# Two mixture-of-experts stages with accumulating scatters: an early token store, weights loaded in mid-stage, shared blocks two places earlier, four tiles normalised on another engine

## The chip, the core and the metric

One core of one Trainium2 chip runs the whole network in one launch. The metric is the device time of one execution in microseconds. Engines are named as in the profile: PE (TensorE), DVE (VectorE), ACT (ScalarE), POOL (GpSimd), SP (SyncE, which only issues DMAs here). `arena`, `tokens`, `blocks`, `shared` are big SBUF tiles, `PS` is PSUM, names that end in `_d` are tensors in HBM.

## What is computed

Two images of 256 channels by 32 x 32 pixels (2048 tokens of 256 channels, float32) pass four residual layers: a deformable convolution, a mixture of experts (called stage 0 here), a gated 7 x 7 convolution, and a second mixture of experts (stage 1). Each of the two stages is, cut down to what matters here:

```python
logits = layernorm(t) @ gate_w                      # 8 experts
top, idx = top_k(logits, 2)                         # two experts for each token
for e in range(8):
    h = act(layernorm(t) @ w1[e])                   # 256 -> 1024
    y = h @ w2[e]                                   # 1024 -> 256
    out = out + weight[:, e] * y
t = t + out
```

After stage 0 the sum is normalised over channels again, as input of the convolution.

## The kernel before

**Blocks.** The 4096 (token, expert) pairs of a stage are sorted by expert into 36 blocks of 128 rows: 31 plain blocks with one expert each, and 5 shared blocks, in which two experts have 64 rows each. `ORDER` (L50) says which block stands at which of the positions p = 0 to 35: a shared block after every six plain ones, so at positions 6, 13, 20, 27 and 34.

**One position.** POOL gathers 128 token rows by an indirect DMA (`gather`, L537) and the 128 routing weights (`weights_of`, L543). PE turns them (`block_in`, L1537), multiplies by the first weights (`up`, L1553; `up_rows`, L1563 and L1565, for a shared block) and, after the next block's `up`, by the second (`down`, L1584 and L1587). DVE scales the result into the one result buffer `yb` (`result`, L1265 in stage 0; L1270 and L1273 in stage 1, which also adds a bias). POOL then adds `yb` to the token rows in HBM by an accumulating indirect DMA (`scatter`, L550). A shared block has two scatters, one for each half, and the second waits until the first has landed, as both may hit the same token. `result(p)` waits until all scatters of position p - 1 have landed, since there is one `yb`; `down(p)` waits until `result(p - 1)` has read PSUM.

**Order on the queues.** POOL works through a loop by hand: at position p it issues `gather(p + 2)`, `weights_of(p + 1)` and `scatter(p - 1)`. SP (`expert_weights`, L383) loads eight experts' weights (2 MB each) into `arena`, waits for all of them and for the routing, copies the first weights of a block within SBUF into one of two buffers (`copies_for`, L391 to L406, 1 MB each), stores the tokens to `tok_d` (L414, and 128 spare rows at L415), loads the convolution's weights `wc` and a bias row (L418, L419, stage 0 only), and goes on with the copies. The scatters may not begin before the tokens are stored (L564). Before the first gather POOL stores the normalised tokens to `th_d` (L527), in stage 1 loads the row of second biases `b2` (L530), stores the routing weights to `w_d` (L532), waits for both stores and for the routing (`routed`, set on DVE at L1242), and issues `gather(0)`.

**End of a stage.** When the last scatter has landed, SP loads the tokens back in four parts (L426). After stage 0 DVE takes statistics of each group of four tiles (`stats_of`, L1086; `scale_of`, L1096 and L1097), ACT takes roots and normalises 16 tiles (`normalise`, L734), PE turns them in eight pairs (`turn_pair`, L1519), and ACT copies the turned pairs out of PSUM (L828). Pair i from 4 on waits for copy i - 4, as four PSUM banks are used in turn. After stage 1 PE turns the tokens and the result is stored.

Of the kernel before, what the change touches and what calls it, by code (L numbers as in the profile page):

```python
# [8 lines left out]
ALU = mybir.AluOpType  # L9
# [4 lines left out]
P = 128  # L14
NIMG, C, H, W = 2, 256, 32, 32
# [33 lines left out]
BIG_RUN = 6  # L49
ORDER = tuple(b for i in range(PAIRED) for b in (*range(i * BIG_RUN, (i + 1) * BIG_RUN), BIGS + i)) + tuple(range(PAIRED * BIG_RUN, BIGS))  # L50

# [34 lines left out]
GT = 4  # L86
# [33 lines left out]
def build(nc, x, consts, wa, row_a, wc, row_c, gates, b1t, ln_cols, b2_row, experts, out):  # L120
    ctx = ExitStack()
    with ctx:
# [206 lines left out]
        def _(sp):  # L329
# [51 lines left out]
            def expert_weights(m):  # L381
                for e in [e for e in range(E) if m == 0 or e != 3]:
                    if m == 1 and e == 0:  # L383
                        sp.wait_ge(s_h2, 4 * NCK)
                    elif m == 1 and e == E - 1:
                        sp.wait_ge(s_wo, NT)
                    sp.dma_start(arena[:, e * EW:(e + 1) * EW], experts[m][e]).then_inc(s_w, 16)
                sp.wait_ge(s_w, 16 * E * (m + 1))
# [21 lines left out]
                if m == 0:  # L410
                    sp.wait_ge(s_tok, NT)
                else:
                    sp.wait_ge(M[1]["resid"], 1)
                sp.dma_start(tok_d[m][0:NTOK, :].rearrange("(p t) c -> p (t c)", p=P), tok).then_inc(s_td, 16)  # L414
                sp.dma_start(tok_d[m][NTOK:, :], tok[:, 0:C]).then_inc(s_td, 16)  # L415
                if m == 0:
                    sp.wait_ge(M[0]["w1cur1"], 16)
                    sp.dma_start(shared[:, 0:WC_N], wc).then_inc(s_wc, 16)  # L418
                    sp.dma_start(shared[:, WC_N:WC_N + C], row_c.partition_broadcast(P)).then_inc(s_wc, 16)  # L419
                for p in range(2, SLOT_BLOCKS):  # L420
                    copies_for(p)

# [182 lines left out]
        def _(act):  # L605
# [215 lines left out]
            for g in range(NG + 1):  # L821
                if g < NG:
                    std_of(g, s_cst, s_cstd, "eps6")
                if g:
                    normalise(tok3, g - 1, s_csc, s_cn)
# [61 lines left out]
        def _(dve):  # L887
# [400 lines left out]
            for g in range(NG + 1):  # L1288
                if g < NG:
                    dve.wait_ge(s_yl[g], 16)  # L1290
                    stats_of(tok3, g, s_cst)
                if g:
                    scale_of(g - 1, s_cstd, s_csc)
            dve.wait_ge(s_wc, 32)
# [95 lines left out]
        def _(pe):  # L1390
# [229 lines left out]
            for i in range(NT // 2):  # L1620
                pe.wait_ge(s_cn, 2 * i // GT + 1)
# [178 lines left out]
```

## Time and profile before

| what | value |
|---|---|
| median of 3 runs | 1136.52 us (1136.0 to 1136.87) |
| the profiled execution | 1135.66 us, span 1133.9 us |
| busy: PE, DVE, ACT, POOL | 944.2, 472.9, 308.6, 427.5 us |
| mean granted clock of TensorE | 0.909 of full speed |
| DMA, mean over the span | 171 GB/s |
| stage 0, first `up` to last scatter landed | 334.46 to 619.71 us |
| stage 1, first `up` to last scatter landed | 822.84 to 1117.02 us |

Times within the run are microseconds from the start of the span. The chain of waits is the work that ended last, followed backwards: what stands in it sets the end. An engine's timeline shows in brackets how long the engine sat idle and what released it. In the windows, DMA share 1.00 means that all 16 DMA engines were busy.

### The profile page before, as it was taken

To read this page: it belongs to the slowest core of one execution; us is meant where nothing else is said; L and a number is where in the kernel's file an instruction comes from. 1 tells how busy PE (TensorE), PEld (TensorE's weight loads), DVE (VectorE), ACT (ScalarE), POOL (GpSimd) and SP (SyncE) were. 2 spreads that over 40 slices of the span, in tenths; PEclk is the share of its full clock that TensorE was granted. 3 is DMA by queue.
4 is the path that set the end of the run, shared out by engine and by line. 5 is a ranking of instruction groups with operands and counts; after the bars stand their busy time and mean duration, and the time that the engine had idled before them with its cause. 6 is when DMAs were issued, how large, how long until landed. Compare 5 with 4: busy or idle time off the path is not lost.

```text
span 1133.9 us, 16532 instructions
## 1 busy us (share of the span) xinstructions
PE 944.2 (83%) x6070; PEld 733.6 (65%) x6070; DVE 472.9 (42%) x795; ACT 308.6 (27%) x782; POOL 427.5 (38%) x343
## 2 busy tenths in 40 slices
PE   7988648998539999999996697895199999999982
PEld 5666446777428898988885332234188879788962
DVE  2944799997750100010010599968701011111011
ACT  2344212210401111111111630004243443334430
POOL 5190049950014454545544410000134454444531
PEclk8977868999859999999998798998589999999997
DMA  3039920001986666666563199848866665656635
GB/s 145 0 57 122 141 43 1 2 1 49 419 359 232 220 187 207 173 220 204 187 199 52 72 291 195 171 137 360 337 234 220 186 201 169 199 169 224 181 103 162
DMA packets 48618, 193.58 MB, mean 171 GB/s; under 512 B 8980, under 2 KB 23220, under 8 KB 34740
## 3 DMA queue, kind: packets, MB, share of 16 engines
q1 hardware_dynamic: 27100, 154.23, 39.5%
q0 software_dynamic: 18512, 30.51, 14.9%
q10 hardware_dynamic: 2928, 7.78, 2.3%
q8 instruction: 51, 0.84, 0.3%
q14 instruction: 27, 0.22, 0.1%
HBM read 67.41 MB, written 25.96 MB: 82 GB/s over the span
## 4 chain that ended last, share of the span: by engine, by line
PE 53%; DMA 20%; DVE 17%; issue 5%; POOL 2%; ACT 2%; DVEq 0%; ACTq 0%; POOLq 0%; SPq 0%
PE PS L1584 13%; DMA tok_d<-blocks,idx_s 12%; PE PS L1553 11%; DVE tokens L1021 7%; PE PS L1665 6%; DMA blocks<-th_d,idx_g 3%; PE PS L1634 2%; PE PS L1478 2%; PE PS L1495 2%; DMA blocks<-w_d,idx_w 2%; PE PS L1563 2%; PE PS L1407 2%; PE PS L1400 2%; POOL tok_d L550 2%; PE PS L1507 1%
## 5 line engine op out<-in xcount | busy, mean ns | idle before, releaser
L1584 PE MATMUL PS<-arena,blocks 128*128 (+1 forms) x1152 | 264.0, 383 | 5.2 <-DVE blocks L1273 4.0
L1553 PEld LDWEIGHTS PS<-blocks,tokens 128*128 128x128 f32 x1984 | 234.2, 195 | 10.6 <-issue 4.5
L1553 PE MATMUL PS<-blocks,tokens 128*128 128x128 f32 x1984 | 237.6, 279 | 3.9 <-ACT blocks L783 1.9
L1584 PEld LDWEIGHTS PS<-arena,blocks 128*128 128x128 f32 (+1 forms) x1152 | 205.8, 184 | 42.5 <-issue 9.2
L550 POOL DMA_INDIRECT tok_d<-blocks,idx_s x82 | 132.4, 1615 | 252.5 <-DVE blocks L1273 119.3
L1495 PE MATMUL PS<-ctab,tokens 128*128 128x128 f32 x800 | 108.2, 286 | 31.7 <-DVE tokens L1021 29.1
L1495 PEld LDWEIGHTS PS<-ctab,tokens 128*128 128x128 f32 x800 | 90.6, 146 | 49.4 <-DVE tokens L1021 49.3
L1265 DVE TENSOR_SCALAR blocks<-PS,blocks 128x256 f32<-128x256 f32 x36 | 17.4, 484 | 251.4 <-PE PS L1584 100.7
L1270 DVE TENSOR_TENSOR blocks<-PS,tokens 128x256 f32<-128x256 f32 (+1 forms) x41 | 17.4, 424 | 250.7 <-DMA tok_d<-blocks,idx_s 133.1
L1021 DVE TENSOR_TENSOR tokens<-arena,PS 128x1024 f32<-128x1024 f32 x100 | 113.4, 1207 | 0.6 <-ACT PS L700 0.6
L798 ACT ACTIVATE blocks<-PS,b_sb 128x128 f32<-128x128 f32 (+1 forms) x328 | 84.1, 384 | 21.1 <-PE PS L1573 20.7
L537 POOL DMA_INDIRECT blocks<-th_d,idx_g x72 | 70.9, 985 | 41.9 <-issue 19.2
L543 POOL DMA_INDIRECT blocks<-w_d,idx_w x72 | 69.0, 959 | 33.2 <-issue 20.4
L527 POOL DMA_DIRECT2D th_d<-tokens x2 | 1.2, 609 | 199.5 <-issue 137.6
L780 ACT ACTIVATE blocks<-PS 128x256 f32<-128x256 f32 x36 | 13.8, 383 | 227.5 <-PE PS L1537 227.5
L783 ACT ACTIVATE blocks<-PS,ln_gb 128x128 f32<-128x128 f32 x72 | 29.0, 453 | 165.3 <-PE PS L1537 161.0
L1320 DVE SCALAR_TENSOR_TENSOR arena<-arena,shared 128x870 f32<-128x870 f32 (+8 forms) x48 | 64.6, 1347 | 1.7
L1665 PE MATMUL PS<-arena,tokens 128*32 128x512 f32 (+1 forms) x448 | 47.6, 584 | 9.6 <-issue 9.6
L1537 PE MATMUL PS<-ctab,blocks 128*128 128x128 f32 x144 | 29.0, 284 | 22.4 <-DMA blocks<-th_d,idx_g 22.3
L793 ACT ACTIVATE blocks<-PS 128x1024 f32<-128x1024 f32 x36 | 36.7, 1019 | 22.3 <-PE PS L1573 19.8
L1665 PEld LDWEIGHTS PS<-arena,tokens 128*32 128x32 f32 x448 | 15.4, 114 | 41.9 <-issue 39.5
L505 POOL TENSOR_TENSOR shared<-shared,arena 128x576 f32<-128x576 f32 x9 | 12.7, 1415 | 71.5 <-DVE blocks L994 70.5
(265 smaller groups left out, 1164.7 us busy)
## 6 DMA issues: line engine op xcount, KB each, us to landing
tokens<-arena SPq DMA_DIRECT2D x77, 1024.0 KB, 4.9
arena<-in_ex SPq DMA_DIRECT2D x16, 2048.0 KB, 21.8
arena<-cpad_d SPq DMA_DIRECT2D x40, 304.0 KB, 10.5
shared<-arena SPq DMA_DIRECT2D x5, 1024.0 KB, 6.9
cpad_d<-arena ACTq DMA_DIRECT2D x6, 722.0 KB, 8.4
th_d<-tokens POOLq DMA_DIRECT2D x2, 2048.0 KB, 15.4
tok_d<-tokens SPq DMA_DIRECT2D x2, 2048.0 KB
tokens<-tok_d SPq DMA_DIRECT2D x8, 512.0 KB, 5.4
```

The source lines that it names most:

```text
L537: nc.gpsimd.indirect_dma_start(out=xd[p % 2], out_offset=None, in_=th_d[m][:, :], in_offset=bass.IndirectOffsetOnAxis(ap=idx_g[:, ORDER[p] ...
L543: nc.gpsimd.indirect_dma_start(out=slot_w[:, ORDER[p]:ORDER[p] + 1], out_offset=None, in_=w_d[m][:, :], in_offset=bass.IndirectOffsetOnAxi ...
L550: nc.gpsimd.indirect_dma_start(out=tok_d[m][:, :], out_offset=bass.IndirectOffsetOnAxis(ap=idx_s[:, column:column + 1], axis=0), in_=yb, i ...
L783: ins = nc.scalar.activation(xT[:, k], PS[:, 0, k * P:(k + 1) * P], ACT.Identity, bias=ln_gb[:, KC + k:KC + k + 1], scale=ln_gb[:, k:k + 1])
L793: ins = nc.scalar.activation(hT[buf].rearrange("p j n -> p (j n)"), h, ACT.Relu)
L798: ins = nc.scalar.activation(hT[buf][:, j, i * n:(i + 1) * n], h[:, j * P + i * n:j * P + (i + 1) * n], ACT.Gelu, bias=b1_sb[:, bass.ds(e ...
L1021: V.tensor_tensor(prodA[n % 4].rearrange("p (a c) -> p a c", c=CG), xi[dx][:, qt * QT + dy:qt * QT + dy + QT, :].rearrange("p t (g c) -> p ...
L1320: V.scalar_tensor_tensor(o, iv[:, y0 + ky - 3:y1 + ky - 3, x0 + kx - 3:x1_ + kx - 3], w, o, ALU.mult, ALU.add).then_inc(s_cv, 1)
L1495: ins = T.matmul(PS[:, RING + k, j * P:(j + 1) * P], prodA[n % 4][:, j * C + k * P:j * C + (k + 1) * P], ident, is_transpose=True, start=( ...
L1553: ins = T.matmul(h[:, j * P:(j + 1) * P], w1cur[p % 2][:, k * HID + j * P:k * HID + (j + 1) * P], xT[:, k], start=(k == 0), stop=(k == KC ...
L1584: ins = T.matmul(PS[0:n, 5, 0:C], hT[p % 2][:, j, 0:n], arena[:, bass.ds(expert * EW + (KC * HID + j * C), C)], start=(j == 0), stop=(j == ...
L1665: ins = T.matmul(PS[g * 32:(g + 1) * 32, n % 2, 0:pairs * W].rearrange("p (y x) -> p y x", y=pairs), diag[o][4 * b + g][:, kx], stack[i % ...
```

## The change

- `ORDER`: shared blocks stand ahead of the plain blocks 4, 10, 16, 22 and 28, so at positions 4, 11, 18, 25 and 32; three plain blocks follow the last one instead of one.
- The token store (both stages) is issued right behind the expert weights, ahead of the waits for the weights and for the routing.
- `wc` and the bias row are loaded behind `copies_for(12)` of stage 0.
- After stage 0 ACT normalises three groups of four tiles; DVE normalises the fourth, and PE's last two pairs wait for that.

```diff
-BIG_RUN = 6
-ORDER = tuple(b for i in range(PAIRED) for b in (*range(i * BIG_RUN, (i + 1) * BIG_RUN), BIGS + i)) + tuple(range(PAIRED * BIG_RUN, BIGS))
+PAIR_BEFORE = (4, 10, 16, 22, 28)
+ORDER = tuple(b for n in range(BIGS) for b in ((BIGS + PAIR_BEFORE.index(n), n) if n in PAIR_BEFORE else (n,)))
...
                     sp.dma_start(arena[:, e * EW:(e + 1) * EW], experts[m][e]).then_inc(s_w, 16)
+                if m == 0:
+                    sp.wait_ge(s_tok, NT)
+                else:
+                    sp.wait_ge(M[1]["resid"], 1)
+                sp.dma_start(tok_d[m][0:NTOK, :].rearrange("(p t) c -> p (t c)", p=P), tok).then_inc(s_td, 16)
+                sp.dma_start(tok_d[m][NTOK:, :], tok[:, 0:C]).then_inc(s_td, 16)
                 sp.wait_ge(s_w, 16 * E * (m + 1))
                 sp.wait_ge(M[m]["routed"], 1)
...
                 for p in range(2):
                     copies_for(p)
-                if m == 0:
-                    sp.wait_ge(s_tok, NT)
-                else:
-                    sp.wait_ge(M[1]["resid"], 1)
-                sp.dma_start(tok_d[m][0:NTOK, :].rearrange("(p t) c -> p (t c)", p=P), tok).then_inc(s_td, 16)
-                sp.dma_start(tok_d[m][NTOK:, :], tok[:, 0:C]).then_inc(s_td, 16)
-                if m == 0:
-                    sp.wait_ge(M[0]["w1cur1"], 16)
-                    sp.dma_start(shared[:, 0:WC_N], wc).then_inc(s_wc, 16)
-                    sp.dma_start(shared[:, WC_N:WC_N + C], row_c.partition_broadcast(P)).then_inc(s_wc, 16)
                 for p in range(2, SLOT_BLOCKS):
                     copies_for(p)
+                    if m == 0 and p == 12:
+                        sp.dma_start(shared[:, 0:WC_N], wc).then_inc(s_wc, 16)
+                        sp.dma_start(shared[:, WC_N:WC_N + C], row_c.partition_broadcast(P)).then_inc(s_wc, 16)
...
-                if g:
+                if 0 < g < NG:
                     normalise(tok3, g - 1, s_csc, s_cn)
...
                     scale_of(g - 1, s_cstd, s_csc)
+            dve.wait_ge(s_csc, NG)
+            for t in tiles_of(NG - 1):
+                ins = V.tensor_scalar(th3[:, t], tok3[:, t], rs16[:, t:t + 1], nb16[:, t:t + 1], ALU.mult, ALU.add)
+            ins.then_inc(s_csc, 1)
...
-                pe.wait_ge(s_cn, 2 * i // GT + 1)
+                if 2 * i // GT < NG - 1:
+                    pe.wait_ge(s_cn, 2 * i // GT + 1)
+                else:
+                    pe.wait_ge(s_csc, NG + 1)
```

SP's queue at the start of stage 0, before (`in_ex` are the expert weights, L398 copies a block's first weights):

```order
L387 DMA arena<-in_ex 128x4096 x7
L393 TENSOR_LOAD btab [waits routed_0,experts_loaded]
...
L398 DMA tokens<-arena 128x2048
...
L398 DMA tokens<-arena 128x2048
L414 DMA tok_d<-tokens 128x4096 [waits tokens_made]
L415 DMA tok_d<-tokens 128x256
L418 DMA shared<-in_wc 128x2393 [waits w1cur1_0]
```

and now:

```order
L387 DMA arena<-in_ex 128x4096 x7
L392 DMA tok_d<-tokens 128x4096 [waits tokens_made]
L393 DMA tok_d<-tokens 128x256
L399 TENSOR_LOAD btab [waits routed_0,experts_loaded]
...
L404 DMA tokens<-arena 128x2048
...
L404 DMA tokens<-arena 128x2048
```

The store has moved ahead of the wait for the routing and of the first two copies, and the load of `wc` has left this place.

POOL's queue at the end of stage 0, before (a wait for `y_stored_0` is the second scatter of a shared block):

```order
L550 DMA tok_d<-blocks,idx_s 2176x256 [waits y_0]
L543 DMA blocks<-w_d,idx_w 128x1 [waits slot_weights_loaded]
L550 DMA tok_d<-blocks,idx_s 2176x256 [waits y_0] x2
L550 DMA tok_d<-blocks,idx_s 2176x256 [waits y_stored_0]
L550 DMA tok_d<-blocks,idx_s 2176x256 [waits y_0]
L575 MEMSET arena 128x6x76
```

and now:

```order
L536 DMA blocks<-th_d,idx_g 128x256 [waits xT_ps_0]
L542 DMA blocks<-w_d,idx_w 128x1 [waits slot_weights_loaded]
L549 DMA tok_d<-blocks,idx_s 2176x256 [waits y_0]
L549 DMA tok_d<-blocks,idx_s 2176x256 [waits y_stored_0]
L542 DMA blocks<-w_d,idx_w 128x1 [waits slot_weights_loaded]
L549 DMA tok_d<-blocks,idx_s 2176x256 [waits y_0] x3
L574 MEMSET arena 128x6x76
```

The second scatter of the last shared block is no longer next to last: three scatters of plain blocks follow it. Stage 1 ends in the same way.

## Rows read from the trace of the kernel before

**Rows 1.** The page, part 4: the chain by line, share of the span

```profile
PE PS L1584 13%; DMA tok_d<-blocks,idx_s 12%; PE PS L1553 11%; DVE tokens L1021 7%; PE PS L1665 6%; DMA blocks<-th_d,idx_g 3%; PE PS L1634 2%; PE PS L1478 2%; PE PS L1495 2%; DMA blocks<-w_d,idx_w 2%; PE PS L1563 2%; PE PS L1407 2%; PE PS L1400 2%; POOL tok_d L550 2%; PE PS L1507 1%
```

**Rows 2.** Chain of waits, end of stage 0: start us, us, what

```profile
607.13 3.85 DMA tok_d<-blocks,idx_s
...
611.24 3.77 DMA tok_d<-blocks,idx_s
...
615.85 3.86 DMA tok_d<-blocks,idx_s
```

**Rows 3.** Chain of waits, end of stage 1

```profile
1104.05 3.73 DMA tok_d<-blocks,idx_s
...
1108.18 1.56 POOL tok_d L550
...
1113.25 3.77 DMA tok_d<-blocks,idx_s
```

**Rows 4.** Chain of waits, stage 0: one `up` and one `down`

```profile
357.47 3.57 PE PS L1553 x32
361.26 3.46 PE PS L1584 x16
```

**Rows 5.** Chain of waits, stage 1: two scatters behind a shared block's

```profile
893.88 5.25 DMA tok_d<-blocks,idx_s
...
900.43 7.81 DMA tok_d<-blocks,idx_s
```

**Rows 6.** Timeline of ACT: start us, us, line, operation, count [idle before, releaser]

```profile
631.87 4.02 ACT L734 ACTIVATE tokens<-tokens,nb,rs 128x256 f32<-128x256 f32 x8
635.79 3.23 ACT L828 ACTIVATE tokens<-PS 128x512 f32<-128x512 f32 x6
...
794.75 7.96 ACT L773 ACTIVATE tokens<-tokens,nb,rs 128x256 f32<-128x256 f32 x16
```

**Rows 7.** Timeline of DVE: the last scale after stage 0, and one scaling within SBUF

```profile
632.20 0.16 DVE L1097 SCALAR_TENSOR_TENSOR nb<-mv,rs 128x4 f32<-128x4 f32 x1
...
1112.62 0.35 DVE L1273 TENSOR_SCALAR blocks<-blocks 128x256 f32<-128x256 f32 x1
```

**Rows 8.** Timeline of PE: the third `up` of stage 0

```profile
349.99 3.81 PE L1553 MATMUL PS<-blocks,tokens 128*128 128x128 f32 x32 [1.04 <-DMA tokens<-arena]
```

**Rows 9.** Timeline of POOL: before the first gather of each stage

```profile
320.31 0.77 POOL L532 DMA_DIRECT2D w_d<-blocks  x1 [14.72 <-DMA th_d<-tokens]
327.83 1.04 POOL L537 DMA_INDIRECT blocks<-th_d,idx_g  x1 [6.75 <-DVE idx_g L1242]
...
809.86 0.58 POOL L530 DMA_DIRECT2D tokens<-in_b_row  x1 [15.51 <-DMA th_d<-tokens]
810.43 0.74 POOL L532 DMA_DIRECT2D w_d<-blocks  x1
815.98 1.04 POOL L537 DMA_INDIRECT blocks<-th_d,idx_g  x1 [4.81 <-DVE idx_g L1242]
```

**Rows 10.** DMA issues, 255 to 360 us: line engine op, KB, us to landing

```profile
w_d<-blocks POOLq DMA_DIRECT2D x1, 16.0 KB, 6.1
```

**Rows 11.** DMA issues, 785 to 830 us

```profile
w_d<-blocks POOLq DMA_DIRECT2D x1, 16.0 KB, 4.7
```

**Rows 12.** Windows: us, busy us (count) of each engine, PE clock, DMA share, GB/s

```profile
324.00:326.00 2.00, 1.14 (x16) 0.97 (x16) 1.83 (x8) 0.00 (x0) 0.00 (x0) 0.50 0.49 205
326.00:328.00 2.00, 0.00 (x0) 0.00 (x0) 1.76 (x11) 0.00 (x0) 0.17 (x1) 0.50 0.00 0
...
808.00:812.00 4.00, 1.14 (x16) 0.97 (x16) 4.00 (x4) 0.00 (x0) 1.31 (x2) 0.50 0.62 205
...
814.00:816.00 2.00, 0.00 (x0) 0.00 (x0) 1.77 (x11) 0.00 (x0) 0.02 (x1) 0.50 0.11 41
```

**Rows 13.** DMA queues, 312 to 318 us: packets, MB, share of 16 engines

```profile
q0 software_dynamic: 79, 1.29, 50.3%
q1 hardware_dynamic: 84, 1.26, 49.1%
```

## Prediction

> **What bounds the kernel now.** I read the page's chain first, then the chain of waits in order of time, at both ends of the expert stages and in their middle, then the timelines and the DMA views at their starts. The chain by line [rows 1] shows two things that the change touches: the matmuls of the expert stages (L1553 and L1584 together 24% of the span) and the landing of the scatters (12%). In the middle of stage 0 PE sets the pace: one plain block costs an `up` of 3.57 and a `down` of 3.46 [rows 4], with 0.22 for a block's two transposes between them (361.26 - 357.47 - 3.57), 7.25 in all. A scatter that lands in 3.8 fits beside that. At a stage's end nothing runs beside it: after the last `down` of a shared block three scatters stand one behind the other [rows 2, 3], and only then may SP load the tokens back.
>
> The sum is made against the profiled execution, 1135.66, which is 0.86 below the median of the runs, 1136.52. I carry the difference over to the median. A difference of 0.2%, 2.3 us, is about what a measurement of this kernel can tell from none.
>
> **Shared blocks two places earlier.** No instruction is added; each gather, copy, scatter and matmul moves with its block on PE, ACT, DVE, POOL and SP. What changes is what is left over when PE has finished. Stage 0, from the issue of the first of the three last scatters at 607.13 to the last landing at 615.85 + 3.86 = 619.71: 12.58 [rows 2]. With three plain blocks at the end, the last PE step but one is followed by only two scatters: 3.85, then from a landing to the next issue 615.85 - (611.24 + 3.77) = 0.84, then 3.86, together 8.55. Gain 4.0. Stage 1 now takes 1113.25 + 3.77 - 1104.05 = 12.97 [rows 3]; after the change 3.73 + 1.30 + 3.77 = 8.80, where 1.30 is landing to issue in stage 1, 900.43 - (893.88 + 5.25) [rows 5]. Gain 4.2.
>
> This needs the shared block's own two scatters and the next one to be over by the time the next-to-last `down` ends. From the end of the shared `down`, PE still does two `up`s, two `down`s and a pair of transposes: 2 x (3.57 + 3.46) + 0.22 = 14.3 [rows 4]. A result and its issue take about as long as from landing to issue, so the scatters need in stage 0 0.84 + 3.85 + 0.26 + 3.77 + 0.84 + 3.86 = 13.4 [rows 2], in time. In stage 1 they need 1.30 + 3.73 + 0.40 + 3.77 + 1.30 + 3.77 = 14.3 [rows 3, 5], where 0.40 is from the first landing to the second issue, and DVE adds the bias to a shared block's halves one after the other, which takes some tenths more: I take 0.5 late. No first-weight copy and no gather is left then, so I take the undisturbed landing of rows 2 and 3. Terms: **-4.0** and 4.2 - 0.5, **-3.7**. Bound below: with the loaded landings of rows 5 (5.25, 7.81) in that place, the gain falls to about 2 each.
>
> **Four tiles on DVE.** ACT normalises groups 3 and 4 in one go, eight tiles in 4.02 [rows 6], and its copies of the turned pairs start only at 635.79, straight behind. PE's fifth pair waits for the first copy, so the copies are on the path. Without four tiles they start 2.0 earlier. DVE has its last scale at 632.36 and needs four scalings of about 0.35, 1.4, to 633.8 [rows 7]; PE comes to the seventh pair only behind the third copy, at about 633.8 + 3 x 3.23 / 6 = 635.4. So DVE's work is covered; if it were not, it would cost at most those 1.4. Everything behind moves along. Term: **-2.0**.
>
> **Start of stage 0.** Now the third `up` waits 1.04 for its weights [rows 8], since their copy is queued behind the token store and `wc`. Both leave that place, so this wait goes; next in line is PE itself. In exchange the store (2.1 MB and 0.13 MB) runs at once behind the expert weights on SP's queue. The engines together move 2.55 MB in 6 us, 0.425 MB per us [rows 13], so the store takes 5.2. The weights end about 325 (share 0.49 from 324 to 326, then 0.00) [rows 12], so the store ends about 330.2, over the time at which the first gather is issued, 327.83 [rows 9]. Its issue is held by the routing now; the store of routing weights landed at 320.31 + 6.1 = 326.4 [rows 9, 10], 0.6 before the routing at 327.0. With the engines busy beyond 325 it may land later: bounds 0, and 3.2 if it lands only when the store has ended and the gather follows at once. I take 1.0, nearer to zero, because most of its time already lies beside full engines. Together with the 1.04: **0.0**, between -1.0 and +2.2.
>
> **Start of stage 1.** The store's wait, `resid`, is over when ACT has done its 16 tiles, 794.75 + 7.96 = 802.7 [rows 6], so the store is queued behind the weights and starts as they end, about 810. There POOL loads `b2` (1 MB) and behind it, on the same queue, stores the routing weights, which land at 810.43 + 4.7 = 815.1 [rows 9, 11], 0.1 before the routing; `gather(0)` goes out at 815.98. The slack is gone. Idle DMA time from 808 to 816 is 0.38 x 4 + 0.89 x 2 = 3.3 [rows 12]; the store needs 5.2. Where two queues have work they share the engines evenly, 1.29 and 1.26 MB [rows 13], so `b2` runs at half speed until the store is through. `b2` alone takes 1.05 / 0.425 = 2.5, so it ends up to 2.5 later, and the routing weights, `gather(0)` and the first `up` with it. The copies of first weights, issued at the same time as now, come behind the store's rest, which by the same count is gone by about 818, before the gather lands. Bounds 0 and 3.3; I take **+2.0**, near the even share. No wait in stage 1 goes in return: PE does not wait for the third block's weights there.
>
> The Trainium skill has a rule on this (DMA: Bandwidth & Descriptors, Queues, rings and completion order): each DMA engine goes round between the rings that have work, packet by packet, a packet being about 9 to 17 descriptors. Rows 13 agree with it for two long streams. For the tiny store of routing weights it speaks against my 1.0 at stage 0, as it would wait one turn and not the rest of the token store; by the rule the sum would be up to 1.0 lower, and the third rival below would be all but shut out.
>
> **`wc` in mid-stage.** 1.36 MB at the rate above is 3.2 of engine time, behind the copies for position 12, where a second copy for the shared block at 11 is queued too. Its users come 200 us later. The next block's copy has a `down` and two further steps of slack. Bounds 0 and the 1.04 that the same load costs now [rows 8]; I take **+0.3**.
>
> Sum: -4.0 - 3.7 - 2.0 + 0.0 + 2.0 + 0.3 = -7.4. The profiled execution would be 1128.3, the median **1129.1**.
>
> **Rivals.**
> 1. *The store hides.* Both starts have idle engines (none busy from 326 to 328, share 0.11 from 814 to 816 [rows 12]); if the routing weights still land in time, the terms are -1.0 and 0, the sum -10.4, the time 1126.1. Against it: 0.1 of slack in stage 1. Chance 0.28.
> 2. *The ends give half.* If the shared block's scatters at position 32 land as in rows 5, the last three blocks turn scatter-bound and the ends give 2 each: sum -3.7, time 1132.8. For it: 5.25 and 7.81 right behind a shared block. Against it: the copies that ran beside those are over by then. Chance 0.09.
> 3. *The store goes first.* If POOL's small DMAs get through only when the store has ended, the starts cost +2.2 and +3.3: sum -3.9, time 1132.6. Against it: the even share of rows 13. Chance 0.13.
> 4. *Slow scatters become the rule (slower).* A block whose scatter lands in 7.81 takes 7.81 + 1.30 = 9.1, against PE's 7.25: 1.9 each [rows 4, 5]. Stage 0 now has few of these. If the new places of the shared blocks and `wc` beside the one at 11 bring stage 0 into this state, 4 such blocks eat the forecast's 7.4, and with 8 the time is 1129.1 + 15.2 = 1144.3. It decides from a mean landing of 7.25 - 1.30 = 5.95. Against it: the spacing of seven is as before. Chance 0.03.
>
> That the change does not do what it says can be left out for the order, which the two lists show. For the time it is rival 2.
>
> **The numbers.** Forecast 0.47 (own range 1127 to 1131), rivals 0.28, 0.09, 0.13, 0.03. The range 1125.0 to 1133.0 takes in rivals 1 to 3 at their middle and leaves out rival 4 and some of the tails. Faster by over 0.2% means under 1134.2: forecast and rival 1 whole, rivals 2 and 3 mostly, 0.92; the same 0.05; slower 0.03.
>
> **What would show it.** Right: at both stage ends two scatters and not three after PE's next-to-last `down`; the stretch from its end to the last landing shorter by 4; ACT's copies straight behind 12 tiles and 2 us earlier; no wait on `tokens<-arena` at the third `up`; in stage 1 `gather(0)` released by the landing of the routing weights and not by DVE, about 2 us after the routing. Wrong: `gather(0)` of stage 1 still released by DVE (rival 1), DVE waiting for scatters in the last three blocks with PE idle (rival 2), first gathers issued only after 330 and 818 (rival 3), PE idle for DVE or gathers through stage 0 (rival 4).

## The result, and the profile after

The changed kernel takes 1126.18 us (median of 6 runs, 1122.38 to 1131.4) against 1136.69 before on the same chip (6 runs, 1134.35 to 1139.71): ratio 0.9913, 95% interval [0.9885, 0.9942]. Forecast was 1129.1. In a later comparison on another chip (run g_after below) the same kernel gave 0.9955 [0.9921, 0.999]. So it is faster, by 0.1% to 1.2% if both intervals are taken together. A few executions fell into a slower state; the ratios and intervals, here and below, leave them out and are not the quotients of the medians, from which they differ by up to 0.3%.

The profiled execution after took 1126.38, its span is 1124.6 against 1133.9. The chain of waits at the end of stage 0 answers to [rows 2] (start us, us, what):

```profile
610.54 0.49 DVE blocks L1264
611.04 0.25 issue
611.29 3.73 PE PS L1587 x16
...
615.80 3.83 DMA tok_d<-blocks,idx_s
619.63 0.02 issue
619.65 3.95 DMA tokens<-tok_d
```

The next-to-last `down` ends at 610.52. Behind it stand one `down` (in whose 3.73 the scatter of the block before it is hidden) and one scatter, where before there were three scatters in a row. From the issue of the first scatter behind that `down` to the reload of the tokens it is 8.35 instead of 12.59. The end of stage 1, to be held against [rows 3], in the same view:

```profile
1093.96 3.83 DMA tok_d<-blocks,idx_s
...
1099.21 1.57 POOL tok_d L549
...
1104.27 3.67 DMA tok_d<-blocks,idx_s
1107.93 0.02 issue
1107.95 3.79 DMA tokens<-tok_d
```

From 1099.21 to the reload it is 8.74 instead of 12.99. The scatter ahead of them lands at 1097.78, just as the next-to-last `down` ends (PE is idle from 1097.76).

After stage 0, the timeline of ACT and PE (start us, us, engine, line, operation, count [idle before <- releaser]), against [rows 6]:

```profile
631.75 2.06 ACT L733 ACTIVATE tokens<-tokens,nb,rs 128x256 f32<-128x256 f32 x4
633.72 3.93 ACT L827 ACTIVATE tokens<-PS 128x512 f32<-128x512 f32 x8
...
634.44 2.07 PE L1522 MATMUL PS<-ctab,tokens 128*128 128x128 f32 x16 [0.76 <-ACT tokens L827]
637.80 4.71 PE L1640 MATMUL PS<-tokens,shared 128*64 128x512 f32 x18 [1.29 <-ACT tokens L827]
```

ACT's copies (L827) start right behind four tiles instead of eight: 14.07 after the reload instead of 16.07 before, the 2.0 of the forecast. PE's last four pairs then take 2.07 in one go, where they took 3.59 before, so the first fused matmul (L1640) comes 3.0 earlier and not 2.0. The same two steps of PE before:

```profile
636.51 3.59 PE L1519 MATMUL PS<-ctab,tokens 128*128 128x128 f32 x16 [2.95 <-ACT tokens L828]
640.87 4.71 PE L1634 MATMUL PS<-tokens,shared 128*64 128x512 f32 x18 [0.78 <-ACT tokens L828]
```

The start of stage 1, POOL's timeline, against [rows 9]:

```profile
806.90 0.59 POOL L529 DMA_DIRECT2D tokens<-in_b_row  x1 [15.37 <-DMA th_d<-tokens]
807.48 0.74 POOL L531 DMA_DIRECT2D w_d<-blocks  x1
816.98 1.03 POOL L536 DMA_INDIRECT blocks<-th_d,idx_g  x1 [8.76 <-DMA w_d<-blocks]
```

`gather(0)` is now released by the landing of the routing weights and no longer by DVE. They take 9.2 to land, against 4.7 [rows 11]:

```profile
w_d<-blocks POOLq DMA_DIRECT2D x1, 16.0 KB, 9.2
```

The DMA views of 808 to 810, 810 to 812 and 812 to 814 (queue, packets, MB, share of 16 engines; q1 is SP's, q0 POOL's) say why:

```profile
q1 hardware_dynamic: 50, 0.80, 93.7%
...
q1 hardware_dynamic: 56, 0.62, 72.4%
q0 software_dynamic: 25, 0.20, 24.2%
...
q0 software_dynamic: 86, 0.70, 83.0%
q1 hardware_dynamic: 82, 0.12, 16.3%
```

From 808 to 810 only SP's queue moves anything, although `b2` was issued at 806.90. The first packet of `b2` starts at 811.4, 4.5 behind its issue, when all but 7 of the store's 128 packets have started; before, it was 1.3 behind. From 812 to 814 the two queues take turns, 86 packets against 82 (most of those are the spare rows, 1 KB each).

The 4.5 is not peculiar to this place. In the kernel before, the store of the routing weights of stage 0, issued at 320.31 while the expert weights were streaming, has its first packet 4.1 behind its issue. DMA views of the kernel before, 322 to 324 and 324 to 325:

```profile
q1 hardware_dynamic: 56, 0.92, 106.9%
...
q1 hardware_dynamic: 23, 0.34, 80.3%
q0 software_dynamic: 14, 0.01, 3.8%
```

In each of the fourteen traces this store in stage 0, and the store of `th_d` in both stages, wait 3.7 to 4.2 for their first packet, each behind a streaming SP queue. So the routing weights of stage 0 had this wait already, and the early store adds little to it. In stage 1 the weights were running out before, and there the early store brings the wait in.

Last, PE in the middle of stage 0, timeline:

```profile
422.81 0.69 PE L1540 MATMUL PS<-ctab,blocks 128*128 128x128 f32 x2 [2.68 <-DMA blocks<-th_d,idx_g]
423.29 4.81 PE L1587 MATMUL PS<-arena,blocks 128*128 x16
```

PE waits 2.68 for a gather. SP's timeline shows what had been issued just then:

```profile
414.18 0.49 SPq L412 DMA_DIRECT2D tokens<-arena  x1
414.71 1.52 SPq L419 DMA_DIRECT2D shared<-in_wc  x1
416.27 1.36 SPq L420 DMA_DIRECT2D shared<-in_row_c  x1
```

The gather of 414.16 lands after 8.6, the scatter of 420.1 after 9.5. In the windows (columns as in [rows 12]) the granted clock falls from 1.00 (2.4 GHz) towards 0.50 (1.2 GHz) behind this wait, and the `down` takes 4.81 instead of 3.62:

```profile
420.00:422.00 2.00, 0.13 (x2) 0.00 (x0) 1.23 (x1) 0.00 (x0) 1.62 (x1) 1.00 0.92 287
422.00:424.00 2.00, 1.19 (x4) 1.10 (x5) 0.00 (x0) 0.38 (x1) 0.99 (x1) 0.57 0.67 195
424.00:426.00 2.00, 2.00 (x7) 1.59 (x7) 0.00 (x0) 0.00 (x0) 0.35 (x1) 0.58 0.94 367
```

**Stretch by stretch.** Whole times hold stretches that the change doesn't touch, so the two profiles, and those of all experiments, are compared in this table. *Start*: from POOL's store of the normalised tokens (issue of `th_d`) to the third `up` in stage 0, to the first `up` in stage 1. *Middle*: from there to the issue of the first scatter that is left over at the end (the third from last in the old order, the last but one in the new). *End*: from there to the reload of the tokens. *Norm*: reload to first fused matmul. *Between*: from there to `th_d` of stage 1. All in us, from the timelines of POOL, PE and SP.

| run | start 0 | middle 0 | end 0 | norm | between | start 1 | middle 1 | end 1 |
|---|---|---|---|---|---|---|---|---|
| before | 45.00 | 257.14 | 12.59 | 21.15 | 152.87 | 29.10 | 281.21 | 12.99 |
| after | 44.40 | 261.51 | 8.35 | 18.15 | 153.11 | 32.84 | 275.46 | 8.74 |
| g_after (the same kernel) | 43.87 | 263.72 | 8.35 | 19.23 | 149.88 | 32.36 | 280.93 | 9.02 |
| e_order | 44.89 | 257.55 | 8.36 | 20.46 | 157.32 | 29.21 | 283.76 | 8.87 |
| e_dve | 46.62 | 261.73 | 12.53 | 19.32 | 152.47 | 29.17 | 275.13 | 13.06 |
| e_store | 44.29 | 261.68 | 12.58 | 21.07 | 153.55 | 33.86 | 278.44 | 12.98 |
| e_wc | 43.89 | 261.32 | 12.62 | 20.94 | 157.00 | 29.24 | 275.30 | 12.95 |
| f_wcstart | 44.03 | 258.85 | 8.34 | 18.24 | 153.83 | 33.79 | 276.45 | 8.84 |
| f_wc15 | 45.26 | 265.56 | 8.42 | 18.18 | 151.87 | 32.52 | 280.40 | 8.92 |
| f_store1 | 44.42 | 261.83 | 8.41 | 18.26 | 153.81 | 33.01 | 279.91 | 9.04 |
| f_wdfirst | 44.56 | 260.61 | 8.50 | 18.37 | 150.89 | 31.41 | 279.13 | 9.07 |
| g_nostore | 43.97 | 257.56 | 8.39 | 19.22 | 155.92 | 29.31 | 279.42 | 9.02 |
| g_nostore_wd | 43.71 | 260.41 | 8.48 | 19.36 | 154.24 | 29.22 | 283.67 | 9.02 |
| g_ord_dve | 45.95 | 257.19 | 8.60 | 19.28 | 155.36 | 32.35 | 275.03 | 9.02 |

Before to after: -0.6 + 4.4 - 4.2 - 3.0 + 0.2 + 3.7 - 5.8 - 4.3, and +0.4 - 0.2 outside: -9.3 of 1133.9 - 1124.6. The middle of stage 1, -5.8, is the largest entry, and no part of the change explains it: in the fourteen rows this stretch lies between 275.0 and 283.8, with no tie to a part, and the one profile of before is near the top of it and that of after near its foot. What was read from one pair of profiles must be tested in the stretches that repeat.

### The profile page after: what moved, and what is told of

Read it like the earlier page. It is cut to its first block, busy times and chain, and to the rows that moved or that the text cites. A ratio compares the mean times of both kernels' runs of the same rounds, so it can differ in the third digit from the quotient of the medians.

```text
span 1124.6 us, 16532 instructions
## 1 busy us (share of the span) xinstructions
PE 942.1 (84%) x6070; PEld 730.9 (65%) x6070; DVE 474.2 (42%) x799; ACT 306.4 (27%) x778; POOL 427.4 (38%) x343
## 3 DMA queue, kind: packets, MB, share of 16 engines
q0 software_dynamic: 18512, 30.51, 14.3%
## 4 chain that ended last, share of the span: by engine, by line
PE 49%; DMA 26%; DVE 14%; issue 5%; ACT 3%; POOL 3%; DVEq 0%; ACTq 0%; POOLq 0%
DMA tok_d<-blocks,idx_s 13%; PE PS L1587 12%; PE PS L1556 9%; DVE tokens L1020 7%; PE PS L1671 6%; DMA blocks<-th_d,idx_g 4%; DMA th_d<-tokens 3%; PE PS L1481 2%; PE PS L1498 2%; DMA blocks<-w_d,idx_w 2%; PE PS L1566 2%; POOL tok_d L549 2%; PE PS L1410 2%; PE PS L1403 2%; PE PS L1510 1%
## 5 line engine op out<-in xcount | busy, mean ns | idle before, releaser
L1540 PEld LDWEIGHTS PS<-ctab,blocks 128*128 128x128 f32 x144 | 17.5, 144 | 36.9 <-issue 25.7
```

The source lines that it names most:

```text
L1540: ins = T.transpose(PS[:, 0, k * P:(k + 1) * P], xd[buf][:, k * P:(k + 1) * P], ident)
```

## Experiments

Each timed run has its before on the same chip; medians are followed by the number of runs. **Theory A** at first: each stage end gives 4.4, the normalising 3.0, the early store costs 3.7 at the start of stage 1, and `wc` costs some 4 in mid-stage. **Rival B** differs by run and is told in each expectation.

### The four parts alone, on the kernel before

**e_order**: the two lines of `ORDER` of the change and nothing else.

```diff
-BIG_RUN = 6
...
+PAIR_BEFORE = (4, 10, 16, 22, 28)
...
```

> Only the order of the blocks is changed; store, wc and normalising stay as before. Theory A (the stage ends give 4.4 each, as in the two traces; the stall of 2.7 us and the slow down behind it in the middle of stage 0 come from wc): 8 to 9 us faster than before, about 1128, and no idle time of PE over 1.5 us near 422. Rival B (the new places of the shared blocks bring the mid-stage stalls, whatever wc does): stage 0 from the third up to the next-to-last down stays near 260.5 instead of 256.2, and the time is 4 to 5 us faster, about 1132. In both the two stage ends are about 9.1 and 10.2 us from the end of the next-to-last down to the last landing.

Measured 1128.6 (12) against 1135.57 (35), ratio 0.9944 [0.9921, 0.9967]; 6.4 faster, between the two. The stage ends are 8.36 and 8.87, so they give 4.2 and 4.1 whatever else happens. No idle time over 1.5 at 422, and the middle of stage 0 at 257.55 is that of before: rival B falls in this run.

**e_dve**: DVE normalises the last group.

```diff
-                if g:
+                if 0 < g < NG:
                     normalise(tok3, g - 1, s_csc, s_cn)
...
```

> Only the last group of four tiles is normalised on DVE. Theory A: ACT's copies start 2.0 us earlier, and the turned pairs follow so closely that TensorE keeps the higher granted clock through them, which gives 1.0 more: 3.0 from the landing of the tokens to the first fused matmul, 18.2 instead of 21.2, time about 1133.5. Rival B: the 1.0 is chance of the one profile; the stretch is 19.2, the gain 2.0, time about 1134.5.

Measured 1132.12 (12), ratio 0.9965 [0.9936, 0.9994]. The interval holds both theories. The stretch is 19.32, as B said: the 2.0 is the work on ACT. The further 1.1 comes and goes, as the table's column shows (18.15 to 18.37 in five runs with this part, 19.22 to 19.36 in the other five). What it goes with is the granted clock. In the profile of after, windows of 634 to 636 and 636 to 638:

```profile
634.00:636.00 2.00, 1.56 (x13) 1.41 (x14) 0.00 (x0) 2.00 (x5) 0.00 (x0) 1.00 0.00 0
636.00:638.00 2.00, 0.71 (x7) 0.50 (x7) 0.00 (x0) 1.66 (x4) 0.26 (x1) 1.00 0.00 0
```

and in g_after, the same kernel, the same four pairs in the timeline, and a window within them:

```profile
639.09 3.65 PE L1522 MATMUL PS<-ctab,tokens 128*128 128x128 f32 x16 [0.76 <-ACT tokens L827]
```

```profile
640.00:642.00 2.00, 2.00 (x11) 2.00 (x10) 0.00 (x0) 1.55 (x4) 0.00 (x0) 0.50 0.00 0
```

PE had done the same work ahead of it in both (four pairs in 1.97 + 1.97, with the same waits to 0.01). In one execution the clock rose to 2.4 GHz there, in the other it stayed at 1.2 GHz. Why, these runs don't show.

**e_store**: the token store in its new place, `wc` in its old one.

```diff
...
+                sp.dma_start(tok_d[m][0:NTOK, :].rearrange("(p t) c -> p (t c)", p=P), tok).then_inc(s_td, 16)
...
                 sp.wait_ge(s_w, 16 * E * (m + 1))
                 sp.wait_ge(M[m]["routed"], 1)
...
                 for p in range(2):
                     copies_for(p)
...
-                sp.dma_start(tok_d[m][0:NTOK, :].rearrange("(p t) c -> p (t c)", p=P), tok).then_inc(s_td, 16)
...
```

> Only the token store goes first in both stages; wc stays behind the first two copies. Theory A: the start of stage 0 is about 0 (the third up waits for its copy no longer or less, the first gather comes up to 1 later), the start of stage 1 costs 3.7, since the store of routing weights stands behind b2, and b2 shares the engines with the token store: 3 to 4 us slower than before, about 1140; the routing weights of stage 1 land in about 9 us. Rival B (the 9.2 us landing of the one profile was chance): gather(0) of stage 1 about 2 later or less, time between 1136 and 1138.5.

Measured 1138.06 (12), ratio 1.0038 [1.0011, 1.0065]: 4.3 slower. Theory A. The routing weights of stage 1 land in 10.7, start 1 is 33.86 instead of 29.10, +4.8; start 0 gives 0.7 back. **This part by itself makes the kernel slower.**

**e_wc**: `wc` and the bias row behind `copies_for(12)`.

```diff
                 for p in range(2, SLOT_BLOCKS):
                     copies_for(p)
+                    if m == 0 and p == 12:
+                        sp.dma_start(shared[:, 0:WC_N], wc).then_inc(s_wc, 16)
...
```

> Only wc and the bias row are loaded behind the copies of position 12; the order is that of before, so that no second copy for a shared block is queued just ahead (the shared block stands at 13). Theory A (wc fills the engines for 3 to 4 us, and the gather that is issued into that lands late, over 7 us instead of about 5.5): the 1.0 wait at the third up goes, 2 to 4 us come back near position 12, in all 0 to 3 slower, 1136.5 to 1139.5. Rival B (wc is hidden, the stall came from the order): 1 faster, about 1135.5, and no idle time of PE over 1.5 us near position 12.

Measured 1133.35 (12), ratio 0.9995 [0.997, 1.002]: no difference. The 1.1 at the third `up` came back (43.89), and PE waited 3.16 at 425.81, behind a gather of 9.0 and beside a scatter of 9.8. But the middle, 261.32, is no longer than in e_dve and e_store (261.73, 261.68), which hold the old order and no `wc` there: those two waited 3.11 at 439 and 2.81 at 437, behind the shared block at position 13. That takes the ground from under part of theory A: a stall of 3 also comes without `wc`.

### Parts of the change undone

**f_wcstart**: the whole change, `wc` back behind the first two copies.

```diff
                 for p in range(2):
                     copies_for(p)
+                if m == 0:
+                    sp.wait_ge(M[0]["w1cur1"], 16)
+                    sp.dma_start(shared[:, 0:WC_N], wc).then_inc(s_wc, 16)
...
-                    if m == 0 and p == 12:
```

> The changed kernel, but wc and the bias row go back behind the first two copies of stage 0. Theory A (in mid-stage wc makes one gather land in 8.6 to 9.0 us and one scatter in 9.5 to 9.8, and PE loses 2.7 to 3.2 there and about 1 more by the lower clock): the stall near 422 goes and the third up waits up to 1 again, so 2 to 4 us faster than the changed kernel. Rival B (two runs without wc in mid-stage had a stall of 2.8 to 3.1 near 438 all the same, so a stall comes from the loaded gathers and scatters behind a shared block and wc only decides where): within 1 of the changed kernel, and a stall near another shared block in this or another run.

Measured 1128.78 (9) against 1137.9 (20), ratio 0.9912 [0.9871, 0.9952]: not to be told from the whole change by time. In the trace the middle of stage 0 is 2.7 shorter than after, and a wait of 1.67 at 424.5 is left. Both readings hold in part.

**f_wc15**: `wc` three positions later.

```diff
-                    if m == 0 and p == 12:
+                    if m == 0 and p == 15:
```

> The changed kernel, but wc and the bias row are loaded behind the copies of position 15 instead of 12, away from the second copy of a shared block. Theory A: wc alone fills the engines for 3 to 4 us; the gather issued into it lands in 6 to 7 us instead of 8.6, PE waits under 1.5 instead of 2.7, and the time is 1 to 2 faster than the changed kernel. Rival B (wc stalls PE wherever it runs): a gather of over 8 us and a stall of 2.5 or more near 445, same time as the changed kernel.

Measured 1132.47 (12), ratio 0.9964 [0.9932, 0.9996]; rival B. The gather behind `wc` lands in 8.3, the scatter in 9.8, and PE waits 4.01 at the new place. It had waited 2.67 at 421 already, with no `wc` near:

```profile
421.05 0.44 PE L1540 MATMUL PS<-ctab,blocks 128*128 128x128 f32 x2 [2.67 <-DMA blocks<-th_d,idx_g]
...
448.29 0.69 PE L1540 MATMUL PS<-ctab,blocks 128*128 128x128 f32 x2 [4.01 <-DMA blocks<-th_d,idx_g]
448.77 6.39 PE L1587 MATMUL PS<-arena,blocks 128*128 x16
```

The stall at the new place needs no second copy of a shared block beside it. That `wc` alone makes it is likely but not shown, since waits of 2.7 to 3.1 also came where no `wc` was near.

**f_store1**: in stage 1 the token store goes back behind the first two copies; in stage 0 it stays early.

```diff
                 for p in range(2):
                     copies_for(p)
+                if m == 1:
+                    sp.wait_ge(M[1]["resid"], 1)
+                    sp.dma_start(tok_d[m][0:NTOK, :].rearrange("(p t) c -> p (t c)", p=P), tok).then_inc(s_td, 16)
...
```

> The changed kernel, but the token store of stage 1 goes back behind the first two copies; the one of stage 0 stays early. Theory A (the early store alone makes the routing weights of stage 1 land in 9.2 to 10.7 us instead of 4.7): they land in under 5.5 us, gather(0) is released by DVE again, routed to first up is 7.6 instead of 11.4, and the time is 3 to 4 us faster than the changed kernel, about 1122. Rival B (the copies of first weights or the gathers then stand behind the store and give it back): first up near 7.6 behind the routing, but PE waits 1 or more for weights at the third or fourth up; 0 to 2 faster.

Measured 1130.73 (6), ratio 0.9906 [0.9873, 0.9938]. Both failed: the routing weights land in 7.0, not under 5.5, the first gather in 7.6, and start 1 is 33.01, with the store out of the way. In this execution SP's weight loads had begun 24.66 before `th_d`, in before 25.63. So the weights were still moving when `b2` and the routing weights were issued. `gather(0)` went out 1.45 behind the first-weight copies, which SP issues at the routing, and beside them it landed in 7.6 instead of 5.1. This made a new theory: the slack at the start of stage 1 is so small that anything left on SP's queue when `b2` is issued costs 3 to 4, be it the store or a late weight. For the late weight the trace of this run does not bear it out. The DMA views of 811 to 813 and of 813 to 815:

```profile
q0 software_dynamic: 108, 0.58, 75.9%
...
q0 software_dynamic: 14, 0.07, 8.2%
```

SP's queue is empty from 811 on, and `b2` has its first packet 1.3 behind its issue, as in the kernel before. Of the routing weights' 16 packets, 15 are through 4.8 behind their issue. The last one comes 1.7 later, behind a single packet of `b2` that took 1.58 instead of 0.31; by then about one of the 16 engines is busy. Why that packet was slow stays open.

**f_wdfirst**: in stage 1 POOL stores the routing weights ahead of loading `b2`.

```diff
-                if m == 1:
-                    pool.dma_start(b2_sb, b2_row.partition_broadcast(P)).then_inc(s["b2"], 16)
                 pool.wait_ge(s["chosen"], 2)
                 pool.dma_start(w_d[m][:, :]...
+                if m == 1:
+                    pool.dma_start(b2_sb, b2_row.partition_broadcast(P)).then_inc(s["b2"], 16)
```

> The changed kernel, but in stage 1 POOL stores the routing weights ahead of the load of b2 on the same queue. Theory A (the routing weights wait for b2 ahead of them on POOL's queue, and b2 is slow because it shares the engines with the token store): they land in about 5 us, gather(0) goes out with the routing or up to 1 later, and the time is 2 to 4 us faster than the changed kernel. Rival B (the token store itself holds POOL's small DMAs, whatever is ahead of them on their queue): they still land in 8 us or more and the time is within 1.

Measured 1128.25 (6), ratio 0.99 [0.9868, 0.9931]. The routing weights land in 6.6, start 1 is 31.41: between the two. With the store in flight, the place behind `b2` is worth 1 to 2.4, though in this run the weights were the latest of all (23.20 ahead of `th_d`). The first `up` then waits 1.32 for its weights' copy, which stands behind the store. Rival B holds in part: even at the head of POOL's queue the routing weights have their first packet only 4.3 behind their issue, where without the early store (g_nostore_wd below) it is 1.3.

### Without the early store

**g_nostore**: the whole change, both token stores back behind the first two copies. **g_nostore_wd**: that, and the edit of f_wdfirst. **g_ord_dve**: the kernel before with the edits of e_order and e_dve. **g_after**: the changed kernel again. The edit of g_nostore:

```diff
-                sp.dma_start(tok_d[m][0:NTOK, :].rearrange("(p t) c -> p (t c)", p=P), tok).then_inc(s_td, 16)
...
                 for p in range(2):
                     copies_for(p)
...
+                sp.dma_start(tok_d[m][0:NTOK, :].rearrange("(p t) c -> p (t c)", p=P), tok).then_inc(s_td, 16)
```

> The changed kernel with the token store of both stages back behind the first two copies; order, normalising and wc stay changed. Theory A (the early store costs 0.6 at the start of stage 0 and 3.5 to 4.7 at the start of stage 1): from the issue of the store of the normalised tokens to the first up 29.2 in stage 1, routing weights landing in 4.5 to 5, and 3 to 5 us faster than the changed kernel. Rival B (in the run with only stage 1's store moved back that stretch was 33.0 all the same, since the expert weights ended 1 later: the cost comes from where the weights end, not from the store): near 33 here too, within 1.5 of the changed kernel.

> As the run with both stores moved back, and in stage 1 POOL stores the routing weights ahead of the load of b2. Theory A: the routing weights land 1 or more ahead of the routing, gather(0) is released by DVE in every run, also where the weights end late; stretch to the first up of stage 1 29.2, time the same as that run to 1.5 faster. Rival B (b2 then lands beside the first copies and the gather and delays them): stretch over 30.5, 1 to 2 slower than that run.

> Only the order and the normalising on DVE are changed; store and wc stay as before. Theory A: two stage ends at 4.2 to 4.4 each and 2 to 3 for the normalising, 10.5 to 11.8 faster than before: as fast as the whole change or up to 1.5 faster, so that the early store and wc together gave nothing or less. Rival B (the early store gives something that the single runs hid in their spread): 1 or more slower than the whole change.

> The changed kernel itself once more, beside the three others on the same chip. Theory A: ratio to before 0.990 to 0.992; routing weights of stage 1 landing in 9 to 10.5 us, stretch from the store of the normalised tokens to the first up 32.5 to 34, a stall of PE of 2.5 to 3.5 near position 12 of stage 0. Rival B (the one profile was a chance case): stretch under 31.5 or no stall over 1.5.

| run | median (runs) | ratio to before, 1136.6 (28) |
|---|---|---|
| g_ord_dve | 1125.37 (6) | 0.99 [0.985, 0.9949] |
| g_nostore_wd | 1126.78 (11) | 0.9904 [0.9869, 0.9939] |
| g_nostore | 1127.4 (12) | 0.9913 [0.9875, 0.995] |
| g_after | 1133.55 (12) | 0.9955 [0.9921, 0.999] |

The three without the early store have medians 6 to 8 below the whole change on the same chip. The intervals of the ratios overlap, but of g_after's twelve times ten are above 1131, and g_ord_dve's six end at 1128.32. Theory A holds for g_nostore, whose start 1 is 29.31, and for g_nostore_wd (29.22); g_ord_dve is 11.2 under its before, as theory A had it, and not slower than the whole change. For g_after neither holds: each of theory A's four figures was missed (the routing weights landed in 8.4), but the effects are there. It repeats start 1 (32.36) and a long wait in stage 0 (5.62 at 452, where the gather went out late behind scatters of 9.9, 6.3 and 6.4). POOL's timelines at the start of stage 1, of g_nostore:

```profile
807.46 0.74 POOL L531 DMA_DIRECT2D w_d<-blocks  x1
812.97 1.03 POOL L536 DMA_INDIRECT blocks<-th_d,idx_g  x1 [4.76 <-DVE idx_g L1241]
```

of g_ord_dve:

```profile
807.68 0.74 POOL L532 DMA_DIRECT2D w_d<-blocks  x1
814.91 1.03 POOL L537 DMA_INDIRECT blocks<-th_d,idx_g  x1 [6.49 <-DMA w_d<-blocks]
```

and of g_nostore_wd:

```profile
806.63 0.78 POOL L529 DMA_DIRECT2D w_d<-blocks  x1 [15.55 <-DMA th_d<-tokens]
807.39 0.57 POOL L531 DMA_DIRECT2D tokens<-in_b_row  x1
812.74 1.03 POOL L536 DMA_INDIRECT blocks<-th_d,idx_g  x1 [4.78 <-DVE idx_g L1241]
```

g_ord_dve has stage 1's start as it was before, and yet pays 3.2 there, as f_store1 did; its weights began 24.59 ahead of `th_d`. The five others with that start, before among them, began 24.86 to 26.23 ahead and took 29.10 to 29.31. g_nostore_wd began as late, 24.67, and took 29.22: with the routing weights ahead of `b2` they landed in 3.0. So the order of these runs fits the theory formed at f_store1, but its cause is not shown. In e_dve the weights' last packet ended 2.46 behind the issue of `b2` and nothing was lost; in g_ord_dve it ended at 2.55, and what came late there was again one packet of `b2`, 1.40 long, with SP's queue empty (15 of 16 packets of the routing weights through after 5.1, the last after 6.5). What makes the weights begin earlier or later is not known either. The early store makes the bad case the rule (32.36 to 33.86 in the five runs with it and `b2` ahead). POOL's order takes the cost away in the one run without the early store, and only a part of it beside the early store (31.41). The combination of g_ord_dve with that edit was not run.

## Why the forecast held, and where it did not

**Stage ends, -4.0 and -3.7: right.** All ten runs with the new order have 8.34 to 8.60 and 8.74 to 9.07, all four without have 12.53 to 12.62 and 12.95 to 13.06. The gain is 4.2 and 4.0 on average; of the 0.5 taken off in stage 1 for lateness 0.3 was too much.

**Four tiles, -2.0: right, and at times more.** ACT's copies start 14.1 to 14.3 behind the reload where they started at 16.1, in each run with this part; 1.1 more comes where PE is granted the higher clock through the last pairs, which the forecast did not have. From the reload to the first fused matmul the gain is 2.1 on average.

**Start of stage 0, 0.0: near the lower bound, -1.0.** The wait at the third `up` is gone, as named. The changed kernel has 44.40 and 43.87 against 45.00; over all runs it is -1.1 (five runs with early store and `wc` away 44.5 on average; four with both in their old places 45.6). The early store itself costs 0.6 there: the three runs with `wc` away and the store late have 43.86. The 1.0 that was taken for late routing weights was too much, they land 0.3 later on average (6.2 against 5.9). Here the rule cited from the Trainium skill (DMA: Bandwidth & Descriptors, Queues, rings and completion order) was the better guide: the tiny store got its turn while the token store was still streaming. What it waited, 4 for its first packet, it had waited before the change too.

**Start of stage 1, +2.0: the mechanism was right, the size wrong.** `gather(0)` is released by the routing weights, as named. But the term was taken near an even share of the engines, from [rows 13], and its upper bound of 3.3 was too low. It measures +3.7 and +3.3 in the changed kernel, +4.8 in e_store. `b2` did not get half of the engines: in the changed kernel it got nothing for 4.5, and by then nearly all of the store was out. This comes near the third rival, but it is not its mechanism: in e_store, f_wcstart and f_wdfirst, where the weights began later, 42 or 43 of the store's 128 packets were still to come when `b2` had its first, after 4.4 to 4.8. So the term that was mis-sized is the wait for the first packet behind a streaming queue, which the sum had as nothing: the even share of [rows 13] is that of two streams long under way. By the same rule of the Trainium skill `b2` should have had every other turn. For the first 4.5 this trace does not agree: 0.00 MB from 808 to 810, where in g_nostore, with SP's queue nearly empty, 0.26 MB came between 807 and 809, `b2` being issued at 806.89. From then on it agrees: 86 packets against 82 from 812 to 814, and in e_store 90 against 90 from 820 to 822. Why the first packet waits so long, no run here shows.

**`wc` in mid-stage, +0.3, at most 1.04: mis-sized.** The term priced a wait for weights; what waits is PE, for a gather that lands late, as do the scatters beside it. Where the landing of the scatters can be told, one scatter beside `wc` takes 8.8 to 9.9 in each run that loads it in mid-stage, and none takes over 7.9 in the runs that don't. With the new order the middle of stage 0 is 260.9 on average with `wc` at 12 (six runs, 257.6 to 263.7) and 257.9 with `wc` at the start (three runs, 257.2 to 258.9): about +3. In g_nostore the middle is 257.56 and PE waits nowhere near `wc`, though a scatter took 9.2 and a gather 8.6, so the 3 is not paid in each execution. How much of that is `wc` alone stays open, since f_wcstart and f_wc15 waited 1.67 and 2.67 near 422 without it, both with the early store, and with the old order two of three runs without it had a stall of 3 anyway.

So the sum came out near the first measurement because two costs that were too small, by 1.7 and about 2.7, were covered by gains that were a little too small (0.2, 0.3, up to 1.0, 0.6 to 1.1) and by a middle of stage 1 that happened to be short in that profile: the mechanisms were mostly right, the closeness of the total was luck. The time of the first measurement, 1126.18, lies outside the forecast's own range of 1127 to 1131 and on rival 1's 1126.1. This is chance too, as rival 1's sign, `gather(0)` of stage 1 released by DVE, is absent. Summed by the averages of the runs it is -4.2 - 4.0 - 2.1 - 1.1 + 3.5 + 3 = -4.9, 0.4%, which is where g_after has it; the 0.9% of the first comparison is within what these times spread.

## What to carry to other kernels

A DMA that "only fills idle engines" must be priced by what is issued next on any other queue and by the slack of that: with a slack of 0.1 us a 2 MB store cost 3 to 5 us here. How long a DMA of one queue waits for its first packet behind a stream on another could be read in the kernel before, 4 us, and was missed. Where work stands in a row at the end of a stage, moving the element with two steps away from the end is a gain that repeated in each run here. And before one pair of profiles is explained, look how far stretches that nothing touched lie apart.

## What the runs showed of the hardware

- A DMA of POOL's that is issued while SP's queue streams packets of 16 KB moves its first packet 3.7 to 4.5 us behind its issue: `th_d` in both stages and the routing weights of stage 0 in all fourteen traces, the head of POOL's queue in stage 1 in the six with the early store. Where SP's queue was running out it was 1.3 (the other eight). After that the two queues take turns packet by packet (86 and 82, 90 and 90).
- A transfer lands with the slowest of its packets: in f_store1 and g_ord_dve one packet of 8 KB took 1.58 and 1.40 us instead of 0.31, and the routing weights behind it had the last of their 16 packets through 1.4 to 1.7 us behind the other 15.
- A load of 1.36 MB in mid-stage (3.2 of engine time by the prediction's rate) delays the indirect transfers beside it by more than that: one scatter took 8.8 to 9.9 and one gather 8.3 to 9.5, where the medians of stage 0 after are 3.9 and 3.8 (without `wc` the longest took 7.9 and 8.8).
- PE's wait of 2.7 to 4.0 for a gather is followed by a lower granted clock, so that the next `down` takes 4.81 (after), 5.35 (e_store) or 6.39 (f_wc15) instead of 3.62.
- Stretches with the same instructions differ from run to run: 275.0 to 283.8 in the middle of stage 1, 149.9 to 157.3 between the stages, and an execution of one kernel on one chip by up to 16 us (g_after, 1124.01 to 1139.99). Differences of 2 us are told apart in stretches that repeat, not in whole times.
